# The unit sum of a feed-forward layer on VectorE, and three query products issued a pass early

### Which function is being tuned?

```python
x = x + tanh(g_xattn[0]) * xattn0(layernorm(x), ctx)   # 16 heads of 64; layer norms on both sides
x = x + tanh(g_ffn[0])   * ffn0(layernorm(x))
x = x + tanh(g_xattn[1]) * xattn1(layernorm(x), ctx)   # 16 heads of 8, keys at strides 1, 2, 4, 8
x = x + tanh(g_ffn[1])   * moe(layernorm(x))           # 16 experts, top 2, and a shared gated part

def ffn0(x):                                            # M = 64 units, INNER = 16 in each
    s = einsum('btd,dm->btm', x, Win) + bin_
    h = relu(s[..., None] * W1 + b1)
    g = einsum('btmh,mh->btm', h, W2) + b2              # the unit sum
    return einsum('btm,md->btd', g, Wout) + bout
```

### Which lines change?

The unit sum goes from TensorE to VectorE: eight steps, each the sum so far plus a tile times a column of weights, the last five of them at the very end of the pass. The blocks of weights (`w2blk`, `same_unit`) and the PSUM bank of the sum fall away. The first three query products of the next group (`n_q`) are issued in the pass ahead: one before and one after the transposes of layer norm 4, one ahead of the gate's transpose; the affine step and the first split that they need come earlier too. The other products are put in another order: five query and two key products now stand ahead of `b_down2`. All query tiles are copied by ScalarE, and of the key tiles 2, 4 and 6 by VectorE. In layer norm 4's turn VectorE copies the bank first, and ScalarE rounds that copy.

```diff
@@ steps()
-            yield from [("a_xb",), ("n_load",), ("a_q", 0)]
-            yield from [("a_q", 1), ("a_q", 2), ("b_g2", 0), ("b_g2", 1), ("b_g2", 2), ("b_g2", 3)]
-            yield from [("a_q", 3), ("a_q", 4), ("b_down2",), ("a_q", 5), ("a_q", 6), ("a_q", 7)]
-            for i in range(4):
-                yield ("a_k", i)
-            yield from [("b_ln3_stats",), ("b_ln3",), ("a_k", 4), ("b_k1",), ("b_kmask",)]
-            for b in range(GB - 1):
-                yield from [("b_v1", b), ("b_vd", b)]
-            yield from [("a_k", 5), ("b_turn3",), ("a_k", 6), ("a_k", 7), ("b_q1",), ("b_v1", GB - 1)]
+            yield from [("a_xb",), ("n_load",)]
+            for i in range(EARLY_Q, PAIRS):
+                yield ("a_q", i)
+            yield from [("a_k", 0), ("a_k", 1), ("b_down2",), ("b_ln3_stats",), ("a_k", 2), ("b_ln3",), ("b_k1",), ("b_kmask",), ("a_k", 3)]
+            yield from [("b_v1", 0), ("b_vd", 0), ("a_k", 4), ("b_v1", 1), ("b_vd", 1), ("b_v1", 2), ("b_vd", 2), ("b_turn3",)]
+            yield from [("a_k", 5), ("a_k", 6), ("b_q1",), ("a_k", 7), ("b_v1", GB - 1)]
@@ end_steps()
-            yield from [("b_merge",), ("a_wo", 0, 0), ("b_merge_turn",), ("a_wo", 0, 1), ("a_norm", 3), ("b_out1",), ("b_ln4_stats",)]
-            yield from [("a_wo", 1, 0), ("a_wo", 1, 1), ("a_wo", 2, 0), ("a_wo", 2, 1), ("b_ln4",), ("a_wo", 3, 0), ("a_wo", 3, 1), ("a_c3t",), ("b_turn4",), ("b_gate",)]
+            yield from [("b_merge",), ("a_wo", 0, 0), ("b_merge_turn",), ("n_affine",), ("a_wo", 0, 1), ("a_norm", 3), ("b_out1",), ("b_ln4_stats",)]
+            yield from [("n_split", 0), ("a_wo", 1, 0), ("a_wo", 1, 1), ("a_wo", 2, 0), ("a_wo", 2, 1), ("b_ln4",), ("a_wo", 3, 0), ("a_wo", 3, 1)]
+            yield from [("a_c3t",), ("n_q", 0), ("b_turn4",), ("n_q", 1), ("b_gate",)]
             for i, name in enumerate(up4_order):
                 if i == 2:
-                    yield ("b_gate_turn",)
+                    yield from [("n_q", 2), ("b_gate_turn",)]
...
-            yield from [("a_x1",), ("b_bc", 0), ("b_bc", 1), ("n_affine",), ("a_late", 1), ("a_late", 2)]
+            yield from [("a_x1",), ("b_bc", 0), ("b_bc", 1), ("a_late", 1), ("a_late", 2)]
...
-            yield from [("n_split",), ("a_late", 3), ("b_out",)]
-
-        Q_ON_DVE = (4, 5, 6, 7)
-        K_ON_DVE = (0, 1, 2)
+                if i > 4:
+                    yield ("a_g2", i - 5)
+            yield from [("n_split", 1), ("a_late", 3), *[("a_g2", i) for i in range(3, 6)], ("b_out",), ("a_g2", 6), ("a_g2", 7)]
+
+        EARLY_Q = 3
+        Q_ON_DVE = ()
+        K_ON_DVE = (2, 4, 6)
@@ VectorE
+            def a_g2(t, i):
+
+                if i < UNITS - 1:
+                    wait(dve, "hid_ready", t, i + 1)
+                else:
+                    wait_moved(dve, "s2", t)
+                if i == 0:
+                    dve.tensor_scalar(g2[:], hid2[0], fcol[:, 2, 0:1], b2col[:, 0:1], ALU.mult, ALU.add).then_inc(sems["g2_step"], 1)
+                else:
+                    wait(dve, "g2_step", t, i)
+                    dve.scalar_tensor_tensor(out=g2[:], in0=hid2[i], scalar=fcol[:, 2, i:i + 1], in1=g2[:], op0=ALU.mult, op1=ALU.add)\
+                        .then_inc(sems["g2_step"], 1)
...
             def b_turn4(t):
+                wait_full(dve, ("xT", 2), t)
+                dve.tensor_copy(xt_f32[:], bank(("xT", 2))).then_inc(moved_of(("xT", 2)), 1)
                 wait(dve, "xt_hi_ready", t, 3)
-                dve.tensor_copy(xt_f32[:], bank(("xT", 2))).then_inc(sems["xt_f32_ready"], 1)
-                split_turned(t, 2)
+                split(xt_lo[:], xt_f32[:], xt_hi[:]).then_inc(sems["xt_lo_ready"], 1)
@@ ScalarE
-            def b_g2(t, part):
-                if part == UNITS // 2 - 1:
-                    wait_full(act, "g2", t)
-                    act.activation(g2[:], bank("g2"), ACT.Identity, bias=b2col[:, 0:1]).then_inc(moved_of("g2"), 1)
...
             def b_turn4(t):
-                turned(t, 2)
+                wait_moved(act, ("xT", 2), t)
+                act.copy(xt_hi[:], xt_f32[:]).then_inc(sems["xt_hi_ready"], 1)
@@ TensorE
-                for i in range(2 * part, 2 * part + 2):
-                    r = slice(M * (i % 2), M * (i % 2) + M)
-                    last = pe.matmul(bank("g2")[r, :], w2blk[:, i, :], hid2[i], start=(i < 2), stop=(i >= UNITS - 2))
...
             def b_down2(t):
-                wait_moved(pe, "g2", t)
+                wait(pe, "g2_step", t, UNITS)
```

More of the change, by code:

```diff
@@ L91, in gated_layers @@
         up2_c = sb("up2_c", [P, UNITS])
-        same_unit = sb("same_unit", [P, M])
-        w2blk = sb("w2blk", [P, UNITS, M])
         b2col = sb("b2col", [P, 1])
@@ L191, in gated_layers @@
         up4_order = [("up4", i) for i in [*range(EB - 2), *range(EB, EB + 2 * SB)]] + ["dT"] + [("up4", i) for i in range(EB - 2, EB)]
-        STEP_B_BANKS = [("g2", 7), ("down2", 6), ("k1", 5), (("v1", 0), 7), (("v1", 1), 6), (("v1", 2), 5), (("v1", 3), 7),
+        STEP_B_BANKS = [("down2", 6), ("k1", 5), (("v1", 0), 7), (("v1", 1), 6), (("v1", 2), 5), (("v1", 3), 7),
                         (("xT", 1), 6), ("q1", 5)]
@@ L198, in gated_layers @@
         for i in range(PAIRS):
-            use(("q", i), [2, 3, 0, 1][i % 4])
+            use(("q", i), [2, 0, 1, 3][i % 4])
         for i in range(PAIRS):
-            use(("k", i), [2, 3, 0, 1, 0, 1, 2, 3][i])
+            use(("k", i), [2, 0, 1, 3][i % 4])
         for b in range(GB):
@@ L330, in gated_layers @@
                         ("b_bn", 3), ("b_stats", 3), ("b_var", 3), ("b_rstd", 3), ("b_normed", 3), ("xbias_ready", 2),
-                        ("xt_f32_ready", 1), ("xt_hi_ready", 3), ("c3_hi_ready", 1), ("c3_split", 1), ("c3_gathered", 1),
-                        ("hid_ready", UNITS - 1), ("kmask_ready", 2), ("s1_done", GB), ("max_ready", GB), ("shifted", GB), ("p1_ready", GB),
+                        ("xt_lo_ready", 1), ("xt_hi_ready", 3), ("c3_hi_ready", 1), ("c3_split", 1), ("c3_gathered", 1),
+                        ("hid_ready", UNITS - 1), ("g2_step", UNITS), ("kmask_ready", 2), ("s1_done", GB), ("max_ready", GB), ("shifted", GB), ("p1_ready", GB),
                         ("sums_ready", GB), ("rsum_ready", 1),
@@ L419, in end_steps @@
                     yield from [("a_s2",), *[("a_up2", j) for j in range(UNITS)]]
-            yield from [("n_split",), ("a_late", 3), ("b_out",)]
-        Q_ON_DVE = (4, 5, 6, 7)
-        K_ON_DVE = (0, 1, 2)
+                if i > 4:
[4 more added lines that the diff above has]
+        K_ON_DVE = (2, 4, 6)
         def tail_steps():
-            yield from [*[("b_g2", i) for i in range(UNITS // 2)], ("b_down2",),
+            yield from [("b_down2",),
                         ("b_ln3_stats",), ("b_k1",), ("b_v1", 0), ("b_vd", 0), ("b_v1", 1), ("b_vd", 1), ("b_ln3",), ("b_turn3",),
@@ L451, in schedule @@
                         pieces[name](t, *more)
-            schedule([("n_norm_stats",), ("n_norm",), ("a_setup",), ("n_turn",), ("n_affine",), ("n_split",), ("a_weights",)], {"n": 0, "a": 0, "b": None})
+            schedule([("n_norm_stats",), ("n_norm",), ("a_setup",), ("n_turn",), ("n_affine",), ("n_split", 0), ("n_split", 1), *[("n_q", i) for i in range(EARLY_Q)], ("a_weights",)], {"n": 0, "a": 0, "b": None})
             schedule(steps(), {"n": 1, "a": 0, "b": None})
@@ L567, in a_setup @@
                 pool.sem_inc(s_zero, 1)
-                step(pool.tensor_tensor(same_unit[:], ident[:, 0:M], ident[:, M:], ALU.add))
                 select(head_mask[:], [[-64, 2], [-DH1, HALF]], 0, 1, ALU.is_ge, 0.0)
@@ L685, in a_late_up2 @@
                                          op0=ALU.mult, op1=ALU.add).then_inc(s_late_done, 1)
-                for i in range(UNITS):
-                    last = dve.tensor_scalar(w2blk[:, i, :], same_unit[:], fcol[:, 2, i:i + 1], None, ALU.mult)
-                last.then_inc(s_late_done, 1)
                 win = win_raw.unsqueeze(1).broadcast_to([P, HALVES, M])
@@ L733, in n_norm, with n_split @@
                 last.then_inc(sems["c_normed"], 1)
[L735 to L738, removed]
+            def n_split(t, i):
+                lo, hi, n = [(lat_lo, lat_hi, TOK), (cn_lo, cn_hi, ROWS)][i]
+                wait(dve, "a_hi", t, i + 1)
+                split(lo[:], a_f32[:, i, 0:n], hi[:]).then_inc(sems["a_split"], 1)
             def a_q(t, i):
@@ L952, in b_out @@
                 residual(x_out, "down4", 3, x3).then_inc(moved_of("down4"), 1)
-            run(dve, {"a_weights": a_weights, "a_late": a_late, "a_late_up2": a_late_up2, "n_norm_stats": n_norm_stats, "n_norm": n_norm, "n_split": n_split, "a_q": a_q, "a_k": a_k, "a_clamp": a_clamp,
-                      "a_rden": a_rden, "a_norm": a_norm, "a_x1": a_x1, "a_ln2": a_ln2, "a_turn2": a_turn2, "b_down2":
```

(25 more changed lines are left out.)

### What does the profiler show before the change?

One profiled execution on the slowest core, in us unless ns is written; L12 is line 12 of the kernel. 1 busy time (PEld: TensorE's weight loads), 2 busy tenths in 40 slices (PEclk: granted clock), 3 DMA queues, 4 the chain that ended last, 5 costly groups with the idle time before them and its releaser, 6 DMA issues.

```text
span 455.3 us, 8870 instructions
## 1 busy us (share of the span) xinstructions
PE 394.5 (87%) x3491; PEld 309.4 (68%) x3491; DVE 276.2 (61%) x855; ACT 224.6 (49%) x384; POOL 78.5 (17%) x145
## 2 busy tenths in 40 slices
PE   0699985989999899989998999899997996575696
PEld 0578884667878676867787776678795765354475
DVE  4756926357996564667884663667864645762343
ACT  2546634556763466366552764556732562342240
POOL 3932005140100123221001140400001224000100
PEclk9999997999999999999999999999998998775599
DMA  6731320100123003001121000001230000000000
GB/s 185 215 75 48 90 55 22 46 0 2 51 64 79 1 1 91 0 1 47 50 71 26 2 22 24 0 1 49 58 87 0 1 23 2 0 0 1 0 1 23
DMA packets 19776, 17.27 MB, mean 38 GB/s; under 512 B 5512, under 2 KB 17432, under 8 KB 19608
## 3 DMA queue, kind: packets, MB, share of 16 engines
q1 hardware_dynamic: 19736, 16.71, 13.5%
HBM read 15.53 MB, written 1.18 MB: 37 GB/s over the span
## 4 chain that ended last, share of the span: by engine, by line
PE 57%; DVE 21%; ACT 7%; DMA 6%; issue 3%; SPq 2%; POOL 2%; DVEq 0%
PE ps L1429 8%; PE ps L1124 7%; PE ps L1131 6%; PE ps L1125 6%; PE ps L1128 6%; DMA rb<-rden_rows 4%; PE ps L1243 4%; PE ps L1287 3%; PE ps L1338 3%; PE ps L1215 3%; PE ps L1232 3%; DVE b_nrm L792 3%; PE ps L1355 2%; DVE mx L850 2%; DVE qT L743 2%
## 5 line engine op out<-in xcount | busy, mean ns | idle before, releaser
L614 POOL TENSOR_TENSOR b_rs<-b_mv,eps 128x4 f32<-128x4 f32 x12 | 2.4, 201 | 245.4 <-DVE b_mv L786 245.4
L1429 PE MATMUL ps<-down_w,hid 128*128 128x128 f32 x320 | 42.5, 282 | 0.6 <-ACT hid L1105 0.6
L1429 PEld LDWEIGHTS ps<-down_w,hid 128*128 128x128 f32 x320 | 38.1, 191 | 6.8 <-issue 4.1
L1028 ACT COPY qT<-ps 128x512 f32<-128x512 f32 x32 | 18.7, 586 | 39.8 <-PE ps L1243 39.8
L1022 ACT ACTIVATE probs<-ps 120x512 f32<-120x512 f32 x64 | 33.2, 603 | 7.9 <-PE ps L1215 7.9
L850 DVE TENSOR_REDUCE mx<-ps 128x4 f32<-128x480 f32 (+1 forms) x64 | 20.7, 387 | 26.8 <-PE ps L1338 26.7
L947 DVE TENSOR_TENSOR hid<-ps,hid 128x512 f32<-128x512 f32 x32 | 21.6, 685 | 18.4 <-PE ps L1421 18.4
L1215 PE MATMUL ps<-qT,kT 64*120 64x128 f32 x512 | 32.0, 274 | 0.0
L1215 PEld LDWEIGHTS ps<-qT,kT 64*120 64x120 f32 x512 | 29.5, 180 | 3.3 <-issue 3.3
L1254 PE MATMUL ps<-wo_s,qT 128*128 128x128 f32 x256 | 30.6, 276 | 1.3 <-DVE qT L765 1.3
L1105 ACT ACTIVATE hid<-ps 128x512 f32<-128x512 f32 x40 | 23.9, 598 | 14.7 <-PE ps L1128 12.5
(11 more groups left out here) (225 smaller groups left out, 916.1 us busy)
## 6 DMA issues: line engine op xcount, KB each, us to landing
rb<-rden_rows SPq DMA_DIRECT2D x32, 256.0 KB, 3.9
c_in<-in_ctx_dram SPq DMA_DIRECT2D x8, 240.0 KB, 3.5
x_in<-in_x_dram SPq DMA_DIRECT2D x4, 256.0 KB, 3.3
kT<-in_L_xattn_Wkv_dram SPq DMA_DIRECT2D x1, 1024.0 KB, 8.1
hid<-in_L_ffn_w_dram SPq DMA_DIRECT2D x2, 512.0 KB, 5.4
out_dram<-xs SPq DMA_DIRECT2D x4, 256.0 KB, 2.4
kT<-in_L_xattn_Wq_dram SPq DMA_DIRECT2D x1, 512.0 KB, 6.0
wo_s<-in_L_xattn_Wo_dram SPq DMA_DIRECT2D x1, 512.0 KB, 7.4
```

Of the source, the lines that this page charges most:

```text
L1429: last = pe.matmul(bank("down4")[:, b * D:(b + 1) * D], hid[:, i, b * N:(b + 1) * N], down_w[:, i, :], start=(i == EB and b == 0), stop=(i ...
```

### What were the times without the change?

| | before |
|---|---|
| median of 3 runs | 457.04 us |
| profiled execution, its own time | 457.22 us |
| its span | 455.3 us |
| mean granted TensorE clock | 0.951 of full speed |
| TensorE matmuls busy | 394.5 us, 87% |
| VectorE busy | 276.2 us, 61% |
| ScalarE busy | 224.6 us, 49% |
| GpSimd busy | 78.5 us, 17% |
| chain that ended last | TensorE 57%, VectorE 21%, ScalarE 7%, DMA 6% |

### What was expected?

TensorE, busy 87% of the span, was taken to bound the kernel where the change acts. 457.0 us less 12.1 plus 0.6 gave 445.5, and leaner first-pass copies made it 445.0, range 440.0 to 451.0.

### Did it help?

Faster: a run takes 1.7% less time than it did.

The kernel after takes 446.58 us, the median of 10 runs (443.58 to 451.99); the kernel before, run beside it, takes 455.04 us, the median of 10 (450.96 to 460.95). The ratio is 0.9831, 95% interval 0.9772 to 0.989: 8.5 us less by the medians. The gain is clear of noise, but the interval includes a gain of 2% and one of 1.1%. The profiled execution of after took 442.99 us, faster than any timed one, so the two traces differ by more than the medians do, 14.0 us in span.

A forecast was written before the change was run, and what follows sets the result against it.

The forecast's parts named there:

- three boundaries between passes: Between passes: about 4.3 us saved at each of two boundaries and 3.5 at the first, 12.1 in all.
- VectorE's chain for the sum: End of a pass: VectorE, free at 272.7, takes eight steps, a split and the residual, together 7.4 us, to 280.1.
- Down2 earlier behind down4: End of a pass: the product with the output weights starts 1.1 to 1.9 us earlier, with VectorE making the sum.
- Three query and two key products out of the way between down2 and the scores: Five products of 0.7 us each go ahead of down2: 3.5 us gone from the 14.7 to the second attention's scores.
- The gate stretch: Layer norm 4 and gate: one query product fills the 1.40 us gap, the others cost about 0.25 and 0.7; cost 0.8.
- The last group: Nothing stands behind the sum: VectorE's nine operations end at 378.3, down2 started at 377.14; 1.1 us lost, perhaps less.
- The slower course: ScalarE's query copies and VectorE's sum hold up banks and down2, 2 us net per pass and in the tail: 464.
- The early query products: Layer norm 4 and gate stretch: one fills a gap, another delays the turn about 0.25 us, the third costs 0.7.
- the first boundary: End of the first pass, where the eight activations pace ScalarE: 3.5 us saved, against about 4.3 at the other two.

### Why the prediction held in direction and place, and missed in size

The names of the stretches: down2 is the product of the unit sum with the output weights, with which layer norm 3 and the second attention begin; the scores are that attention's first product; down4 is the product of the experts' hidden values with their output weights, near the end of a pass. The merge's output product ends the second attention, and the gate product, between it and down4, chooses the experts.

The main cause. The kernel is faster because the unit sum's sixteen matmuls, 3.6 us of TensorE in each pass, went to VectorE, where they are eight steps of at most 0.75 us. With the sum alone put back on TensorE, directly ahead of down2, the early query products and the new order kept, the kernel took 455.6 us; it takes 446.6 with the sum on VectorE, and 455.3 before the change. Part of these 9 us is ScalarE's eviction of the sum, which TensorE then waits for (0.79 us), and the lower clock behind waits. The new order is there to use the gain: seven products fill the time in which VectorE sums, and TensorE waits only 1.28 us. What VectorE's sum would gain in the old order was not run.

The sum of the prediction. For a kernel of 457.0 us it had 12.1 us saved at three boundaries between passes, 0.6 lost at the end, and 445 us. The time came to 446.6 us, within the range of 440 to 451, but part of the small distance is chance: the median of before fell from 457.04 (3 runs) to 455.04 (10 runs). The saving was 8.5 us where 12 was forecast. Up to the last down2, the two pairs of traces gained 8.6 and 5.9 us where the forecast's terms, 12.1 less 0.6, come to 11.5. The first two full passes gained 2.2 us each on average where 4.3 was forecast. The three stretches from down2 to down2 gained 7.3 and 6.6 us, the loss ahead of the last group included. Term by term:

- VectorE's chain for the sum: 7.4 us forecast from the time it comes free to the last step. It took 7.3 (268.49 to 275.78), so this term was right. The seven steps with two tensors take 0.751 us each, as a residual from PSUM does (0.75), and the first, with one, 0.54 in the full passes. The Trainium skill, page "VectorE: DVE Perf Modes", section "The perf-mode tier table (the rule you actually need)", has float32 tensor_scalar from SBUF at twice the base rate and tensor_tensor at the base rate. The two durations here stand in that order, but 1.4 to 1 and not 2 to 1.
- Down2 earlier behind down4, 1.1 to 1.9 us forecast: 1.0 came, as down4 to down2 fell from 7.1 to 6.1 us.
- Three query and two key products out of the way between down2 and the scores, 3.5 us forecast: 2.8 came. This term was too large: it took the stretch as TensorE's work and gave the layer norm 3 chain 11 us, enough by its own length, without the queue on VectorE. Layer norm 3's turn (its transposes) needs a bank that VectorE frees only behind the norm, the first unpacking of values and the copy of key tile 4, and TensorE idles 2.11 us there. With the first unpacking ahead of the norm and that copy on ScalarE, the scores came 11.1 us behind down2 in place of 12.1, which is the 11.2 that the forecast of 3.5 us amounts to.
- The gate stretch, 0.8 us of cost forecast: in the first two passes of both pairs of traces gate to down4 grew by 1.2 us, and the stretch ahead of the gate fell by 0.3 on average, 0.9 us in all. In the third pass, which has no early products, gate to down4 took 11.4 us against 10.8 at full clock before. The third query product is paid, as forecast, and the first expert product waits for ScalarE's rounding, which now stands behind VectorE's copy.
- The scores to the merge's output product: put at nothing without a reason, it grew by 0.7 us on average in the three passes. In this stretch the third of the first attention's four reciprocals go to DRAM and come back; from their end on VectorE to the product that uses them it took 6.05 to 6.53 us before and 6.58 to 7.66 after, 0.7 us more on average. In VectorE's program order the merge stands behind that product. That this is the 0.7 us was not tried, nor why the round trip is longer.
- The last group: the wait for the sum costs 1.3 us ahead of down2 (5.71 us of stretch in place of 4.37) where 1.1 was worked out and 0.6 booked, and 0.9 us more in down2 itself, which has the lower clock. In the traces the group is nevertheless 5.4 us shorter. That goes with the clock: with two key products moved in the passes ahead, and the last group's program untouched, it took 77.9 us in place of 72.8; and with the sum back on TensorE, where before had it, 72.1.
- The slower course, ScalarE's copies and VectorE's sum costing 2 us in each of three full passes and in the tail, was put at 464 us; 457 and four times 2 make 465.

The granted clock. Within each kernel the time goes with the mean granted clock of the run: before 461.8 us at 0.941 and 448.8 at 0.973, after 452.0 at 0.942 and 443.0 at 0.968. A straight line through 13 runs of before, taken beside the experiments, and one through 12 of after have nearly the same slope, 3.4 us for 0.01 of clock, and at their common mean clock of 0.956 they stand at 455.6 and 447.0 us. So the traces, at 0.951 and 0.968, overstate the change by what 0.017 of clock is worth, by that slope 5.8 of their 14.2 us in time, and 8.4 to 8.6 us are left, as by the medians. Some 7 of these are the three passes; the rest, in the first pass and the last group, was not separated. That both kernels lie on such lines does not say whether a kernel's own waits bring its clock down. The Trainium skill, page "TensorE: Matmul & The Clock Gate", section "What's actually happening", has the clock at half while TensorE is idle and at full while it is busy; behind a wait of 5.71 us down2's eight matmuls took 2.07 us and behind 1.28 us 1.16, which agrees; waits of about 2 us were followed by either clock.

The early query products. They were forecast to pay for themselves in part by filling gaps. With them moved behind down4, the first two full passes were 0.6 us shorter, and the kernel 4 us slower by the medians: the gain is all at the end of the first pass. There they fill idle time ahead of layer norm 2's turn, 0.90 us of it left in place of 2.48, and do not stand between that pass's activations and down2. TensorE waits for a bank in both cases, 2.23 us with them early and 2.01 without; in these two traces only the matmuls behind the second had the lower clock. At like mean clocks the two kernels are some 2 us apart or less (449.96 us at 0.951 against 449.11 at 0.950), so how much of the 4 us is the products' place is open. The prediction had counted less at the first boundary, 3.5 us in place of 4.3.

The way to slower that was named, ScalarE's copies and VectorE's sum holding up the banks and down2, exists: 1.28 us of wait ahead of down2 in a pass, 5.71 in the last group, where down2 had come 4.37 us behind down4 before, and 2.23 us for a bank at the end of the first pass. It is smaller than what TensorE saves.

### What carries over to other kernels?

Work may be moved off the busiest engine even where it costs more on the other, as long as that one has the time in the same stretch: the sum's 3.6 us in a pass became 5.8 us on VectorE, and the kernel gained 8.5 us in all. Then read the receiving engine's program order, for each wait of the busiest one now hangs on what stands ahead in that queue; here the norm's place and one copy took 1 us a pass. When kernels differ by 2%, compare them at like granted clocks or stretch by stretch at full clock: down2 to the scores and down4 to down2 repeated within 0.03 us in two traces of a kernel, while its times spread by 2 to 3%.

### What did the runs show that I had not expected?

- The clock of the last group differs where its program does not. In two traces of before the group took 78.2 us both times, in two of after 72.8 and 72.7, with the sum back on TensorE 72.1, and with two products moved in earlier passes 77.9. A difference that two pairs of traces repeat may still be the clock's.
- The length of one wait does not tell the clock behind it. A wait of 2.57 us ahead of down2 was followed by the lower clock in it (2.08 us for eight matmuls), one of 1.28 us was not (1.16 us). But behind a wait for a bank at the end of the first pass the matmuls had full clock after 2.23 and 2.41 us, in the two traces of after, and the lower one after 1.98 and 2.01 us, with the sum back on TensorE and with the early products moved. Behind 1.40 us the gate's eight matmuls took 0.42 us in one pass of before and 0.66 in another.
- The round trip of the third reciprocals through DRAM was mostly longer in the three full passes of the kernels with the sum on VectorE (6.23 to 7.66 us, 15 passes) than with it on TensorE (6.05 to 6.53 us, 9 passes). No run here separates the cause.
